# Attention scores on two 64-row halves of TensorE, with keys and queries stacked by way of DRAM

## The chip, the core and the metric

The kernel runs on one core of one Trainium2 chip. The metric is device time in microseconds (us) of one execution. A core has TensorE (PE in the profile; PEld is its weight load), VectorE (DVE), ScalarE (ACT), GpSimd (POOL) and SyncE (SP), which work from instruction streams of their own and wait for each other by semaphores.

## What is computed

A block of three layers on `x` (32 batches, 64 queries, 128 channels) and a context `ctx` (32 batches, 1601 keys, 96 channels). The change touches the first layer only, a cross attention with 16 heads of 8 channels:

```python
q = (query @ Wq + bq).reshape(B, Nq, H, D).transpose(0, 2, 1, 3)
k = (key_value @ Wk + bk).reshape(B, Nkv, H, D).transpose(0, 2, 1, 3)
v = (key_value @ Wv + bv).reshape(B, Nkv, H, D).transpose(0, 2, 1, 3)
attn = jnp.einsum('bhqd,bhkd->bhqk', q, k) * scale
attn = jax.nn.softmax(jnp.clip(attn, -CLAMP, CLAMP), axis=-1)
x = jnp.einsum('bhqk,bhkd->bqhd', attn, v).reshape(B, Nq, Cq)
return x @ Wo + bo
```

Its `query` is the layer norm of `x`. A gated linear attention with a feed-forward part and a slot layer follow.

## The kernel before

The attention runs over 32 batches, two to a turn of the loop (`u` is 0 for an even batch, 1 for an odd one; `pe_body`, `act_batch`, `dve_body`). A batch has its 1601 keys in 13 blocks of 128 (the last has 65). Scores are computed with keys in the rows of the result and head and query in its 1024 columns, so that a block's exponential is one ScalarE instruction on two PSUM banks.

Scores need more than one float16 product. Each float32 key and query is split into a high and a low float16 part (`dve_keys`, L347 and L349, `k_parts`; `q_parts`). The contraction stacks four copies of 32 channels (four heads): keys high, low, high, low against queries high, high, low, low. It is 128 rows deep, and one matmul covers four heads, 256 columns. To keep heads apart, `q_blocks` (L384, GpSimd) multiplies the stacked queries by a mask into `q_bd`. A block has four such matmuls, `pe_scores` (L433). The stacking crosses partitions, so DMAs do it: `stack_keys` (L360) issues 16 transfers of 32 partitions for every batch on SP's queue, and `stack_queries` (L365) issues 16 once, half on SP's queue and half on ScalarE's.

The order on TensorE is written out by hand. Step `i` of a batch is: scores of block `i+1` (in the last step, block 0 of the next batch); what `TURNS` lists for this step, which is keys (`pe_keys`, L330) in steps 0 to 2 and values (`pe_values`, L338) in steps 4 to 10, both for the next batch; in steps 3 and 11 of an even batch a gather (`pe_finish`, L378) of the two batches before; then `pe_pv` (L403), the exponentials of block `i` times the values, as float32 matmuls on four strips of 32 columns. A float32 matmul shows as two instructions in the trace.

Waits that matter here: scores of block `i+1` wait for the exponential of block `i-1` (two buffers in PSUM), the exponential (L470) waits for the scores and for PV of two blocks before, PV waits for its exponential. Scores of block 0 also wait for `k_stacked` (all 16 transfers) and `q_ready` (GpSimd's blocks). VectorE turns the keys of the next batch from PSUM in steps 0 to 3, waiting ahead of the first chunk for `k_stacked` of the batch before; SP starts `stack_keys` when the fourth chunk is done. SP also loads the context of the batch after next (L689), issued once the last values of the next batch are computed. Ahead of the loop, GpSimd waits for `q_stacked` before it builds the first blocks, and the 4 MB load of later weights (L684) is issued on SP behind the queries' transfers.

Of the kernel before, what the change touches and what calls it, by code (L numbers as in the profile page):

```python
# [14 lines left out]
F16 = mybir.dt.float16  # L15
I32 = mybir.dt.int32
ALU = mybir.AluOpType
# [3 lines left out]
P = 128  # L21
B, NQ, C = 32, 64, 128
NKV, CKV = 1601, 96
# [13 lines left out]
KCH = [(c * CH, min(CH, NKV - c * CH)) for c in range(-(-NKV // CH))]  # L37
KBL = [(i * P, min(P, NKV - i * P)) for i in range(NB)]
V_COPIES = 12
NSTACK = 16  # L40
UNITS = len(KCH) + 4


# [10 lines left out]
def pack():  # L54

    first = [("x_wq", C, C), ("x_wk", CKV, C), ("x_wv", CKV, C), ("centre", P, P), ("mean", P, SUBS[""] * 32),
             ("pick", P, NC * SUBS[""]),
             ("head_mask", P, H), ("row_mask", P, 4), ("bias_a", P, 4)]
    second = [("sel_num", P, 4 * P), ("sel_den", P, 4 * P), ("ident", P, P), ("ones", P, P), ("x_wo", C, C),
              ("g_wq", C, C), ("g_wk", C, C), ("g_wv", C, C), ("spread", 3 * 2 * H, 2 * P),  # L60
              ("g_wg1", C, P), ("g_wg2", P, C),
              ("g_wog", C, C), ("g_wo", C, C), ("w_gate", C, HID), ("w_up", C, HID), ("w_down", C, 4 * C),
              ("head_sum", P, D * P), ("head_centre", P, P), ("head_mean", P, SUBS["head_"] * 32),
              ("head_back", P, NC * SUBS["head_"] * P),
              ("bias_b", P, 21), ("w1x", C, P),
              ("w1s", C, P), ("w2", P, SLOTS), ("b2", P, SLOTS), ("wih", C, 3 * C), ("whh", C, 3 * C),
              ("s_wq", C, P), ("s_wk", C, P), ("s_wv", C, C), ("s_wvp", C, C), ("s_wo", C, C),
              ("slots", C, SLOTS)]
    where, widths = {}, []
    for a, group in enumerate((first, second)):  # L70
# [14 lines left out]
def perceiver(nc, x_t, ctx_t, w_a, w_b, out_t):  # L85
    with ExitStack() as stack:
# [42 lines left out]
        def halves(cols):  # L129
            return carve(cols // 2).bitcast(F16)  # L130
# [8 lines left out]
        v_sb = [carve(NB * PAIRS * 32).rearrange("p (n h m) -> p n h m", n=NB, h=PAIRS) for _ in range(2)]  # L139

        q_stack = halves(4 * TOK).rearrange("p (g t) -> p g t", g=4)
        q_bd = [halves(H * NQ).rearrange("p (g h q) -> p g h q", g=4, h=4) for _ in range(2)]
        p_start = used[0]
        p_sb = [carve(H * NQ) for _ in range(2)]
        o_sb = carve(4 * P)
# [22 lines left out]
        real_all = small[:, 940:1004]  # L168
        real_min = small[:, 452:453]


        class Signals(dict):

# [167 lines left out]
        def dve_keys(dve, c, bank, stacked, high):  # L341

            k0, n = KCH[c]
            hi, lo = k_parts[:, 0, k0:k0 + n], k_parts[:, 1, k0:k0 + n]
            if stacked is not None and c == 0:
                dve.wait_ge(s["k_stacked"], stacked)
            V.tensor_scalar(hi, ps[:, bank, 0:n], bias("x_bk"), None, ALU.add).then_inc(s["k_high"], 1)  # L347
            dve.wait_ge(s["k_high"], high)
            V.scalar_tensor_tensor(lo, ps[:, bank, 0:n], bias("x_bk"), hi, ALU.add, ALU.subtract)\  # L349
                .then_inc(s["turn_out"], 1)  # L350

        def g_keys(c):
            k0, n = KCH[c]
            return V.tensor_scalar(gk_sb[:, k0:k0 + n], ps[:, c, 0:n], bias("x_bk"), None, ALU.add)

        def stack_keys(queue, u):

            for g in range(4):
                for c in range(4):
                    queue.dma_start(k_stack[u][32 * c:32 * c + 32, g, :], k_parts[32 * g:32 * g + 32, c % 2, :])\  # L360
                        .then_inc(s["k_stacked"], 16)

        def stack_queries(queue, g):
            for c in range(4):
                queue.dma_start(q_stack[32 * c:32 * c + 32, g, :], q_parts[32 * g:32 * g + 32, c // 2, :])\  # L365
                    .then_inc(s["q_stacked"], 16)

        def dve_values(u, g, bank):
# [12 lines left out]

        def q_blocks(b, u):

            return G.tensor_tensor(q_bd[u], q_stack[:, :, bass.ds(b * NQ, NQ)].unsqueeze(2).broadcast_to([P, 4, 4, NQ]),  # L384
                                   w("row_mask").unsqueeze(1).unsqueeze(3).broadcast_to([P, 4, 4, NQ]), ALU.mult)

        def g_q_blocks(b):
            return G.tensor_tensor(gq_bd.rearrange("p (h q) -> p h q", h=H),
# [35 lines left out]
        def pe_scores(pe, b, u, i):  # L424

            n, par = NB * b + i, (NB * u + i) % 2
            if i == 0:
                pe.wait_ge(s["q_ready"], b + 1)
                pe.wait_ge(s["k_stacked"], 16 * NSTACK * (b + 1))
            pe.wait_ge(s["exp_done"], n + 1)  # L430
            k0, rows = KBL[i]
            for g in range(4):
                mm = PE.matmul(ps[0:rows, 2 * par + g // 2, (g % 2) * 256:(g % 2 + 1) * 256],  # L433
                               k_stack[u][:, g, k0:k0 + rows],
                               q_bd[u][:, g, :, :].rearrange("p h q -> p (h q)"), start=True, stop=True)
            mm.then_inc(s["score_ps"], 1)

        def pe_gather(pe, j, kind):
# [48 lines left out]
        def dve_body(dve, j, first=False, last=False):  # L487
            for u in range(2):
                b = 2 * j + u
                for i in range(UNITS):  # L490
                    if last and u == 1:
                        break
                    dve.wait_ge(s["turn_ps"], turn(b, i) + 1)
                    if i < 4:
                        dve_keys(dve, i, 6 + i % 2, 16 * NSTACK * (b + 1), 4 * (b + 1) + i + 1)
                    else:
                        dve_values(1 - u, i % 4, 6 + i % 2).then_inc(s["turn_out"], 1)
                if u == 0 and not first:
                    dve_gather(dve, j - 1)
                dve.wait_ge(s["pv_done"], NB * b + NB + 2)  # L500
                V.tensor_copy(o_sb.rearrange("p (i u q) -> p i u q", i=4, u=2)[:, :, u, :],  # L501
                              ps[:, 4 + u, 0:2 * P].rearrange("p (i q) -> p i q", i=4)).then_inc(s["acc_out"], 1)
            if last:
                dve_gather(dve, j)
# [168 lines left out]
        @block.sync  # L673
        def _(sp):
            sp.dma_start(WA[:, :], w_a).then_inc(s["wa_in"], 16)
            sp.dma_start(ctx_sb[0], ctx_t[0, :, :]).then_inc(ctx_in[0], 16)
            sp.dma_start(X[:, :], x_t).then_inc(s["x_in"], 16)
            sp.dma_start(ctx_sb[1], ctx_t[1, :, :]).then_inc(ctx_in[1], 16)
            sp.wait_ge(s["turn_out"], 4 + 2)
            stack_keys(nc.sync, 0)  # L680
            sp.wait_ge(s["q_low"], NC)
            for g in range(2):
                stack_queries(nc.sync, g)
            sp.dma_start(WB[:, :], w_b).then_inc(s["wb_in"], 16)  # L684
            with sp.Fori(0, HALF - 1) as j:
                for u in range(2):

                    sp.wait_ge(s["turn_ps"], UNITS * (2 * j + u) + 8)
                    sp.dma_start(ctx_sb[u], ctx_t[bass.ds(2 * j + u + 2, 1), :, :].rearrange("a c k -> (a c) k"))\  # L689
                        .then_inc(ctx_in[u], 16)  # L690
                    sp.wait_ge(s["turn_out"], UNITS * (2 * j + u) + 8 + 4 + 2)
                    stack_keys(nc.sync, 1 - u)
            sp.wait_ge(s["turn_out"], UNITS * (B - 2) + 8 + 4 + 2)
            stack_keys(nc.sync, 1)
            sp.wait_ge(s["flag_ready"], 1)
            f = sp.value_load(flag[0:1, 0:1])
            with sp.If(f < P):
                with sp.Fori(0, B) as b:
                    g_load(sp, b)

            sp.wait_ge(s["gla_step"], 2 + 3 * NC)
            for k in range(4):
                for a in range(3):
                    sp.dma_start(v_stack[k][32 * a:32 * a + 32, :], v_parts[a][32 * k:32 * k + 32, :])\
                        .then_inc(s["v_stacked"], 16)
            for c in range(NC):
                sp.wait_ge(s["final"], c + 1)
                sp.dma_start(out_t[:, c * CH:(c + 1) * CH], chunk(AT, c)).then_inc(s["out_done"], 16)
            sp.wait_ge(s["out_done"], 16 * NC)

        @block.gpsimd
        def _(pool):
            for u in range(2):
# [1 line left out]
            pool.wait_ge(s["wa_in"], 16)  # L715
            G.tensor_copy(back.rearrange("p (k n) -> p k n", n=P),
                          w("pick").unsqueeze(2).broadcast_to([P, NC * SUBS[""], P])).then_inc(s["back_set"], 1)
            pool.wait_ge(s["q_stacked"], 16 * NSTACK)
            with pool.Fori(0, HALF) as j:
                for u in range(2):  # L720
                    pool.wait_ge(s["q_free"], 2 * j + u + 1)
# [203 lines left out]
        def _(act):  # L925
# [3 lines left out]
            for c in range(NC):  # L929
                act.wait_ge(s["q_sb"], c + 1)  # L930
                A.copy(chunk(q_parts[:, 0, :], c), chunk(QT, c)).then_inc(s["q_high"], 1)
            act.wait_ge(s["q_low"], NC)
            for g in range(2, 4):
                stack_queries(nc.scalar, g)
            with act.Fori(0, HALF) as j:
                for u in range(2):
                    act_batch(act, j, u)
# [409 lines left out]
```

## Time and profile before

| what | value |
|---|---|
| median of 3 runs | 1058.42 us (1055.46 to 1058.47) |
| span of the profiled execution | 1053.3 us |
| granted TensorE clock, mean over the span | 0.959 |
| TensorE busy | 953.0 us |
| ScalarE busy | 536.2 us |
| VectorE busy | 484.8 us |
| GpSimd busy | 119.2 us |
| the attention loop, first to last scores | 46 to 723 us |

The span runs from the first to the last instruction of one execution; the times are of executions that also hold what lies around it. Busy times are sums over a whole engine and say nothing of which engine another one waits for; that is read in a stretch. "L433" is line 433 of the kernel. Matmuls overlap, so how far their starts lie apart tells what one costs in a row of them, and the duration of one tells how long it took from start to end. "x4" counts instructions that one line of a timeline merges.

### The profile page before, as it was taken

Reading aid. Unit: us, or ns where it says so; the run is one execution under the profiler, and the core shown is the slowest. Engines: PE = TensorE matmul, PEld = TensorE weight load, DVE = VectorE, ACT = ScalarE, POOL = GpSimd, SP = SyncE. Lnnn points to the kernel's source line nnn. Section 1 sums busy time; section 2 is a strip of 40 time slices with the busy share of each in tenths; the row PEclk is TensorE's granted clock in tenths of the full one; section 3 lists DMA queues with packets and bytes.
Section 4 is the critical chain, followed back from the end, with each engine's and each line's share of the span. In section 5 each row is a group of like instructions: output and inputs, shape, how many; then the busy total and the mean of one; then the engine's idle time right before and its main releaser. Section 6 shows DMA issues by size and latency. Waiting matters only on the chain.

```text
span 1053.3 us, 26216 instructions
## 1 busy us (share of the span) xinstructions
PE 953.0 (90%) x10766; PEld 624.1 (59%) x10766; DVE 484.8 (46%) x788; ACT 536.2 (51%) x571; POOL 119.2 (11%) x70
## 2 busy tenths in 40 slices
PE   7499999999999999999999999997966667995977
PEld 4267766776667767776677667764622225455465
DVE  4333434334434344334433443431759966344754
ACT  1256666666666666666666656665340021232433
POOL 1100001000100010001000100000015642001000
PEclk9799999999999999999999999998987899997989
DMA  5744443454344433544344434420020000000001
GB/s 162 243 109 118 106 121 86 104 122 114 88 104 110 118 96 93 121 109 105 93 111 115 109 86 118 111 68 3 1 60 0 0 1 0 1 1 1 0 1 40
DMA packets 30546, 82.98 MB, mean 79 GB/s; under 512 B 9264, under 2 KB 9264, under 8 KB 30256
## 3 DMA queue, kind: packets, MB, share of 16 engines
q1 hardware_dynamic: 30128, 81.44, 31.0%
q10 hardware_dynamic: 384, 1.05, 0.4%
q8 instruction: 25, 0.41, 0.2%
q14 instruction: 9, 0.07, 0.0%
HBM read 25.27 MB, written 1.05 MB: 25 GB/s over the span
## 4 chain that ended last, share of the span: by engine, by line
PE 80%; DVE 10%; issue 6%; POOL 1%; SPq 1%; DMA 1%; ACT 1%; DVEq 0%; POOLq 0%
PE PS L403 22%; PE PS L433 21%; PE PS L330 9%; PE PS L338 9%; PE PS L222 3%; PE PS L378 3%; PE PS L608 2%; DVE arena L1117 2%; PE PS L230 2%; PE PS L209 2%; DVE arena L1109 1%; PE PS L816 1%; PE PS L822 1%; PE PS L818 1%; SPq L360 1%
## 5 line engine op out<-in xcount | busy, mean ns | idle before, releaser
L470 ACT ACTIVATE arena<-PS 128x1024 f32<-128x1024 f32 (+1 forms) x416 | 424.3, 1024 | 240.9 <-PE PS L433 237.0
L433 PE MATMUL PS<-arena 128*128 128x256 f16 (+1 forms) x1664 | 258.8, 278 | 13.9 <-issue 13.5
L403 PE MATMUL PS<-arena 128*32 128x128 f32 x6656 | 268.4, 278 | 0.5 <-ACT arena L470 0.5
L403 PEld LDWEIGHTS PS<-arena 128*32 128x32 f32 x6656 | 156.9, 109 | 98.9 <-issue 45.5
L370 DVE COPY arena<-PS 128x512 f32<-128x512 f32 (+1 forms) x128 | 75.5, 591 | 291.8 <-PE PS L338 291.8
L433 PEld LDWEIGHTS PS<-arena 128*128 128x128 f16 (+1 forms) x1664 | 132.4, 100 | 106.1 <-issue 93.5
L384 POOL TENSOR_TENSOR arena<-arena,WA 128x1024 f16<-128x1024 f32 x32 | 60.6, 1896 | 623.3 <-PE PS L403 585.1
L338 PE MATMUL PS<-WA,arena 96*128 96x128 f32 (+1 forms) x832 | 128.4, 274 | 1.6 <-DVE QT L1044 1.6
L330 PE MATMUL PS<-arena,WA 96*128 96x512 f32 (+1 forms) x256 | 109.7, 533 | 6.4 <-DMA arena<-ctx_t 6.4
L338 PEld LDWEIGHTS PS<-WA,arena 96*128 96x128 f32 (+1 forms) x832 | 108.8, 187 | 5.3 <-DVE QT L1044 2.5
L347 DVE TENSOR_SCALAR arena<-PS,WA 128x512 f16<-128x512 f32 (+1 forms) x128 | 80.5, 629 | 50.8 <-PE PS L330 35.9
L349 DVE SCALAR_TENSOR_TENSOR arena<-PS,WA,arena 128x512 f16<-128x512 f32 (+1 forms) x128 | 81.4, 636 | 4.5
L330 PEld LDWEIGHTS PS<-arena,WA 96*128 96x128 f32 x256 | 43.0, 198 | 27.9 <-issue 23.5
L608 PE MATMUL PS<-arena,WB 128*128 128x512 f32 x96 | 42.9, 597 | 2.0 <-DVE arena L1126 1.4
L968 ACT COPY arena<-PS 128x512 f32<-128x512 f32 x4 | 2.2, 587 | 81.9 <-PE PS L633 81.9
L501 DVE COPY arena<-PS 128x256 f32<-128x256 f32 x32 | 13.6, 425 | 60.4 <-PE PS L403 58.5
L1117 DVE TENSOR_TENSOR_SCAN arena<-arena 128x2048 f32<-128x2048 f32 x8 | 39.3, 4909 | 0.3
L222 PE MATMUL PS<-stat,back 128*128 128x128 f32 x224 | 28.2, 289 | 10.9 <-DVE stat L262 5.5
L633 PE MATMUL PS<-arena,WB 128*128 128x512 f32 x32 | 22.4, 822 | 15.8 <-DVE arena L598 14.5
L222 PEld LDWEIGHTS PS<-stat,back 128*128 128x128 f32 x224 | 27.1, 202 | 12.3 <-DVE stat L262 6.4
L633 PE MATMUL PS<-AT,WB 128*128 128x512 f32 x32 | 22.2, 822 | 13.3 <-DVE AT L598 12.8
L378 PE MATMUL PS<-arena,WB 128*128 128x128 f32 x256 | 33.7, 275 | 0.5 <-DVE arena L501 0.5
(182 smaller groups left out, 699.3 us busy)
## 6 DMA issues: line engine op xcount, KB each, us to landing
arena<-arena SPq DMA_DIRECT2D x512, 100.1 KB, 2.2
arena<-ctx_t SPq DMA_DIRECT2D x32, 600.4 KB, 4.4
WB<-w_b SPq DMA_DIRECT2D x1, 4106.5 KB, 15.3
arena<-arena SPq DMA_DIRECT2D x20, 128.0 KB, 2.6
X<-x_t SPq DMA_DIRECT2D x1, 1024.0 KB, 7.3
arena<-arena ACTq DMA_DIRECT2D x8, 128.0 KB, 4.9
out_t<-AT SPq DMA_DIRECT2D x4, 256.0 KB, 2.3
WA<-w_a SPq DMA_DIRECT2D x1, 340.0 KB, 3.1
```

The costliest lines, as they stand in the source:

```text
L222: mm = PE.matmul(ps[:, bank, k * n:(k + 1) * n], matrix[:, at:at + P], stats[:, 0:n], start=True, stop=True)
L330: return PE.matmul(ps[:, bank, 0:n], w("x_wk"), ctx_sb[u][:, k0:k0 + n], start=True, stop=True)
L338: mm = PE.matmul(ps[0:n, bank, o:o + P], ctx_sb[u][:, k0:k0 + n], w("x_wv"), start=True, stop=True)
L347: V.tensor_scalar(hi, ps[:, bank, 0:n], bias("x_bk"), None, ALU.add).then_inc(s["k_high"], 1)
L349: V.scalar_tensor_tensor(lo, ps[:, bank, 0:n], bias("x_bk"), hi, ALU.add, ALU.subtract)\
L370: return V.tensor_copy(v_sb[u][0:rows, 4 * g:4 * g + n, :, 0:16], ps[0:rows, bank, 0:n * P].rearrange("p (n h m) -> p n h m", n=n, h=PAIRS))
L378: mm = PE.matmul(ps[:, bank, at:at + width], w(("sel_num", "sel_den")[k])[:, i * P:(i + 1) * P], o[:, i * width:(i + 1) * width], start=(i ...
L384: return G.tensor_tensor(q_bd[u], q_stack[:, :, bass.ds(b * NQ, NQ)].unsqueeze(2).broadcast_to([P, 4, 4, NQ]), w("row_mask").unsqueeze(1). ...
L403: mm = PE.matmul(ps[32 * c:32 * c + 32, 4 + u, r * P:(r + 1) * P], v_sb[u][0:rows, i, h, :], p_sb[par][0:rows, h * P:(h + 1) * P], start=( ...
L433: mm = PE.matmul(ps[0:rows, 2 * par + g // 2, (g % 2) * 256:(g % 2 + 1) * 256], k_stack[u][:, g, k0:k0 + rows], q_bd[u][:, g, :, :].rearra ...
L470: A.activation(p_sb[par][0:rows, :].rearrange("p (a n) -> p a n", a=2), ps[0:rows, 2 * par:2 * par + 2, :], ACT.Exp).then_inc(s["exp_done" ...
L608: PE.matmul(ps[0:rows, banks + c, :], weight, chunk(src, c), start=True, stop=True)\
```

## The change

Scores are computed by eight matmuls a block in place of four. Each takes 64 rows of the array and 128 columns (two heads): half 0 (rows 0 to 63) holds heads 0 to 7 and writes the first of the two PSUM banks, half 1 heads 8 to 15 and the second. A stack is now four copies of 16 channels. For that the channels of keys and queries are put into another order on the host (`turned`, in the weights, biases and `head_mask`), and `row_mask` and `q_bd` have half the columns.

The stacking goes through two DRAM scratches. `store_keys` writes `k_parts` in two transfers, SP waits for them (`k_stored`), and `stack_keys` reads it back in four transfers of 32 partitions. Queries likewise: two stores, a wait, four loads on SP's queue and four on ScalarE's. VectorE's wait ahead of a batch's keys is now for `k_stored`.

```diff
@@ perceiver
+        k_turn = nc.dram_tensor("k_turn", (2, 2, 2, 64, NKV), F16).ap()
+        q_turn = nc.dram_tensor("q_turn", (2, 2, 64, TOK), F16).ap()
@@ dve_keys
             if stacked is not None and c == 0:
-                dve.wait_ge(s["k_stacked"], stacked)
+                dve.wait_ge(s["k_stored"], stacked)
@@ stacking
+        def store_keys(queue, u):
+            for half in range(2):
+                queue.dma_start(k_turn[u, half].rearrange("a p k -> p a k"), k_parts[64 * half:64 * half + 64, :, :])\
+                    .then_inc(s["k_stored"], 16)
         def stack_keys(queue, u):
-            for g in range(4):
-                for c in range(4):
-                    queue.dma_start(k_stack[u][32 * c:32 * c + 32, g, :], k_parts[32 * g:32 * g + 32, c % 2, :])\
+            for half in range(2):
+                rows = k_turn[u, half].rearrange("a (x g) k -> (a x) (g k)", g=4)
+                for c in range(2):
+                    at = 64 * half + 32 * c
+                    queue.dma_start(k_stack[u][at:at + 32, :, :].rearrange("p g k -> p (g k)"), rows)\
                         .then_inc(s["k_stacked"], 16)
-        def stack_queries(queue, g):
+        def store_queries(queue):
+            for half in range(2):
+                queue.dma_start(q_turn[half].rearrange("a p t -> p a t"), q_parts[64 * half:64 * half + 64, :, :])\
+                    .then_inc(s["q_stored"], 16)
+        def stack_queries(queue, half):
+            rows = q_turn[half].rearrange("a (x g) t -> a x (g t)", g=4)
             for c in range(4):
-                queue.dma_start(q_stack[32 * c:32 * c + 32, g, :], q_parts[32 * g:32 * g + 32, c // 2, :])\
+                at = 64 * half + 16 * c
+                queue.dma_start(q_stack[at:at + 16, :, :].rearrange("p g t -> p (g t)"), rows[c // 2])\
                     .then_inc(s["q_stacked"], 16)
@@ q_blocks
-            return G.tensor_tensor(q_bd[u], q_stack[:, :, bass.ds(b * NQ, NQ)].unsqueeze(2).broadcast_to([P, 4, 4, NQ]),
-                                   w("row_mask").unsqueeze(1).unsqueeze(3).broadcast_to([P, 4, 4, NQ]), ALU.mult)
+            return G.tensor_tensor(q_bd[u], q_stack[:, :, bass.ds(b * NQ, NQ)].unsqueeze(2).broadcast_to([P, 4, 2, NQ]),
+                                   w("row_mask").unsqueeze(1).unsqueeze(3).broadcast_to([P, 4, 2, NQ]), ALU.mult)
@@ pe_scores
             for g in range(4):
-                mm = PE.matmul(ps[0:rows, 2 * par + g // 2, (g % 2) * 256:(g % 2 + 1) * 256],
-                               k_stack[u][:, g, k0:k0 + rows],
-                               q_bd[u][:, g, :, :].rearrange("p h q -> p (h q)"), start=True, stop=True)
+                for half in range(2):
+                    part = slice(64 * half, 64 * half + 64)
+                    mm = PE.matmul(ps[0:rows, 2 * par + half, g * P:(g + 1) * P],
+                                   k_stack[u][part, g, k0:k0 + rows],
+                                   q_bd[u][part, g, :, :].rearrange("p e q -> p (e q)"), start=True, stop=True)
@@ SP, in the loop (and likewise ahead of it and for the last batch)
                     sp.wait_ge(s["turn_out"], UNITS * (2 * j + u) + 8 + 4 + 2)
+                    store_keys(nc.sync, 1 - u)
+                    sp.wait_ge(s["k_stored"], 32 * (2 * j + u + 2))
                     stack_keys(nc.sync, 1 - u)
@@ SP, ahead of the loop
             sp.wait_ge(s["q_low"], NC)
-            for g in range(2):
-                stack_queries(nc.sync, g)
+            store_queries(nc.sync)
+            sp.wait_ge(s["q_stored"], 32)
+            stack_queries(nc.sync, 0)
@@ ScalarE, ahead of the loop
-            act.wait_ge(s["q_low"], NC)
-            for g in range(2, 4):
-                stack_queries(nc.scalar, g)
+            act.wait_ge(s["q_stored"], 32)
+            stack_queries(nc.scalar, 1)
```

## Rows read from the trace of the kernel before

**Rows 1.** The page: shares of the chain that ended last, by engine.

```profile
PE 80%; DVE 10%; issue 6%; POOL 1%; SPq 1%; DMA 1%; ACT 1%; DVEq 0%; POOLq 0%
```

**Rows 2.** Windows of one even and one odd batch, from step 0's scores on.

```profile
390.42:412.52 22.10, 22.10 (x315) 15.66 (x311) 9.12 (x17) 14.34 (x15) 1.90 (x1) 1.00 0.45 108
412.52:432.80 20.28, 20.28 (x298) 13.72 (x294) 7.94 (x15) 13.36 (x14) 1.90 (x1) 1.00 0.43 102
```

**Rows 3.** Timeline, a step with values: start us, us, engine, line, operation.

```profile
400.15 0.62 PE L433 MATMUL PS<-arena 128*128 128x256 f16 x4
...
400.60 0.61 PE L338 MATMUL PS<-WA,arena 96*128 96x128 f32 x4
...
401.14 0.65 PE L403 MATMUL PS<-arena 128*32 128x128 f32 x16
...
401.72 0.62 PE L433 MATMUL PS<-arena 128*128 128x256 f16 x4
```

**Rows 4.** Timeline in windows so narrow that last starts of groups show.

```profile
400.49 0.27 PE L433 MATMUL PS<-arena 128*128 128x256 f16 x1
...
400.94 0.28 PE L338 MATMUL PS<-WA,arena 96*128 96x128 f32 x1
...
401.50 0.29 PE L403 MATMUL PS<-arena 128*32 128x128 f32 x4
```

**Rows 5.** Matmuls of three lines: ns min/median/max (400 to 402; L378: 724 to 728).

```profile
L403 PE MATMUL PS<-arena x24: 269/272/297, 399.8 to 401.5; 128*32 128x128 f32 x24
...
L433 PE MATMUL PS<-arena x7: 273/275/283, 400.1 to 401.9; 128*128 128x256 f16 x7
...
L378 PE MATMUL PS<-arena,WB x16: 273/274/377, 725.6 to 727.3; 128*128 128x128 f32 x16
```

**Rows 6.** Timeline, two steps of the last batch.

```profile
714.06 2.15 ACT L470 ACTIVATE arena<-PS 128x1024 f32<-128x1024 f32 x2 [0.16 <-PE PS L433]
...
715.13 0.65 PE L403 MATMUL PS<-arena 128*32 128x128 f32 x16
...
715.71 0.62 PE L433 MATMUL PS<-arena 128*128 128x256 f16 x4
...
716.37 2.15 ACT L470 ACTIVATE arena<-PS 128x1024 f32<-128x1024 f32 x2 [0.16 <-PE PS L433]
```

**Rows 7.** Timeline, scores at the end of the even and the odd batch.

```profile
411.39 0.62 PE L433 MATMUL PS<-arena 128*128 128x256 f16 x4
...
412.52 0.62 PE L433 MATMUL PS<-arena 128*128 128x256 f16 x4
...
429.22 0.62 PE L433 MATMUL PS<-arena 128*128 128x256 f16 x4
...
430.57 0.64 PE L433 MATMUL PS<-arena 128*65 128x256 f16 x4
...
431.71 0.62 PE L433 MATMUL PS<-arena 128*128 128x256 f16 x4
...
432.90 0.50 PE L433 MATMUL PS<-arena 128*128 128x256 f16 x3
```

**Rows 8.** SP's timeline in the odd batch, and the page's DMA issues (KB each, us to landing).

```profile
419.10 10.07 SPq L360 DMA_DIRECT2D arena<-arena  x16
...
arena<-arena SPq DMA_DIRECT2D x512, 100.1 KB, 2.2
arena<-ctx_t SPq DMA_DIRECT2D x32, 600.4 KB, 4.4
WB<-w_b SPq DMA_DIRECT2D x1, 4106.5 KB, 15.3
...
out_t<-AT SPq DMA_DIRECT2D x4, 256.0 KB, 2.3
```

**Rows 9.** Timeline ahead of the loop: queries' transfers, GpSimd's first blocks.

```profile
32.13 5.91 ACTq L365 DMA_DIRECT2D arena<-arena  x8
...
43.99 3.75 POOL L384 TENSOR_TENSOR arena<-arena,WA 128x1024 f16<-128x1024 f32 x2 [38.19 <-DMA arena<-arena]
```

More of the change, by code:

```diff
@@ L39 @@
 V_COPIES = 12
-NSTACK = 16
+K_COPIES = 4
+Q_COPIES = 8
 UNITS = len(KCH) + 4
@@ L57, in pack @@
              ("pick", P, NC * SUBS[""]),
-             ("head_mask", P, H), ("row_mask", P, 4), ("bias_a", P, 4)]
+             ("head_mask", P, H), ("row_mask", P, 2), ("bias_a", P, 4)]
     second = [("sel_num", P, 4 * P), ("sel_den", P, 4 * P), ("ident", P, P), ("ones", P, P), ("x_wo", C, C),
@@ L141, in perceiver @@
         q_stack = halves(4 * TOK).rearrange("p (g t) -> p g t", g=4)
-        q_bd = [halves(H * NQ).rearrange("p (g h q) -> p g h q", g=4, h=4) for _ in range(2)]
+        q_bd = [halves(PAIRS * NQ).rearrange("p (g e q) -> p g e q", g=4, e=2) for _ in range(2)]
         p_start = used[0]
@@ L428, in pe_scores @@
                 pe.wait_ge(s["q_ready"], b + 1)
-                pe.wait_ge(s["k_stacked"], 16 * NSTACK * (b + 1))
+                pe.wait_ge(s["k_stacked"], 16 * K_COPIES * (b + 1))
             pe.wait_ge(s["exp_done"], n + 1)
@@ L494, in dve_body @@
                     if i < 4:
-                        dve_keys(dve, i, 6 + i % 2, 16 * NSTACK * (b + 1), 4 * (b + 1) + i + 1)
+                        dve_keys(dve, i, 6 + i % 2, 32 * (b + 1), 4 * (b + 1) + i + 1)
                     else:
@@ L679, in _ @@
             sp.wait_ge(s["turn_out"], 4 + 2)
+            store_keys(nc.sync, 0)
+            sp.wait_ge(s["k_stored"], 32)
             stack_keys(nc.sync, 0)
             sp.wait_ge(s["q_low"], NC)
-            for g in range(2):
-                stack_queries(nc.sync, g)
+            store_queries(nc.sync)
+            sp.wait_ge(s["q_stored"], 32)
+            stack_queries(nc.sync, 0)
             sp.dma_start(WB[:, :], w_b).then_inc(s["wb_in"], 16)
@@ L691, in _ @@
                     sp.wait_ge(s["turn_out"], UNITS * (2 * j + u) + 8 + 4 + 2)
+                    store_keys(nc.sync, 1 - u)
+                    sp.wait_ge(s["k_stored"], 32 * (2 * j + u + 2))
                     stack_keys(nc.sync, 1 - u)
             sp.wait_ge(s["turn_out"], UNITS * (B - 2) + 8 + 4 + 2)
+            store_keys(nc.sync, 1)
+            sp.wait_ge(s["k_stored"], 32 * B)
             stack_keys(nc.sync, 1)
@@ L717, in _ @@
                           w("pick").unsqueeze(2).broadcast_to([P, NC * SUBS[""], P])).then_inc(s["back_set"], 1)
-            pool.wait_ge(s["q_stacked"], 16 * NSTACK)
+            pool.wait_ge(s["q_stacked"], 16 * Q_COPIES)
             with pool.Fori(0, HALF) as j:
@@ L1276 @@
     mask = (head[:, None] == np.arange(H)[None, :]).astype(np.float32)
+    turned = np.arange(P).reshape(2, 4, 16).transpose(0, 2, 1).reshape(P)
     sel_num, sel_den = np.zeros((P, 4, P), np.float32), np.zeros((P, 4, P), np.float32)
@@ L1303 @@
     bih, bhh = f("bih").reshape(3, C), f("bhh").reshape(3, C)
-    cols = dict(x_bq=i["L0_xattn_bq"], x_bk=i["L0_xattn_bk"], x_bv=i["L0_xattn_bv"], x_bo=i["L0_xattn_bo"],
+    cols = dict(x_bq=i["L0_xattn_bq"][turned], x_bk=i["L0_xattn_bk"][turned], x_bv=i["L0_xattn_bv"], x_bo=i["L0_xattn_bo"],
                 scale1=a("scale1"), scale2=a("scale2"), bg1=a("bg1"), bg2=a("bg2"), bog=a("bog"), b1=f("b1"),
@@ L1316 @@
     mats = dict(
-        x_wq=i["L0_xattn_Wq"], x_wk=i["L0_xattn_Wk"], x_wv=i["L0_xattn_Wv"], x_wo=i["L0_xattn_Wo"],
+        x_wq=i["L0_xattn_Wq"][:, turned], x_wk=i["L0_xattn_Wk"][:, turned], x_wv=i["L0_xattn_Wv"], x_wo=i["L0_xattn_Wo"],
         centre=np.eye(P, dtype=np.float32) - np.float32(1.0 / C), mean=mean.reshape(P, -1),
         pick=pick.reshape(P, -1), head_centre=np.eye(P, dtype=np.float32) - same * np.float32(1.0 / D),
-        head_mean=head_mean.reshape(P, -1), head_back=head_back.reshape(P, -1), head_mask=mask,
-        row_mask=mask[:32, :4][np.arange(P) % 32], bias_a=columns(BIAS_A),
+        head_mean=head_mean.reshape(P, -1), head_back=head_back.reshape(P, -1), head_mask=mask[turned],
+        row_mask=mask[:16, :2][np.arange(P) % 16], bias_a=columns(BIAS_A),
         sel_num=sel_num.reshape(P, -1), sel_den=sel_den.reshape(P, -1), ident=np.eye(P, dtype=np.float32),
```

## The prediction, made before the changed kernel was run

> **What bounds the kernel now.** I read the page first. the chain of work that ended last is 80% TensorE and 1% DMA [rows 1]. I then cut the attention loop into its batches. The windows of one batch of each parity (22.10 us with the two gather steps, 20.28 us without) show TensorE busy for the whole of both, ScalarE for 13 to 14 us, VectorE for 8 to 9 us, at a granted clock of 1.00 [rows 2]. So a TensorE stretch that gets shorter shows in the time until another chain takes over. Third, one ordinary step in order of time (four score matmuls, four instructions of values, sixteen of probabilities times values, "PV"): it runs 400.15 to 401.72, 1.57 us, with no wait; 0.45 of it are scores, 0.54 values, 0.58 PV [rows 3].
>
> Of the 13 steps of a batch, those with no keys, values or gather between scores and PV are the bare ones: one in an even batch (the last step), three in an odd one (the fourth and the last two), and all of the last batch. The other 12 and 10 are mixed. With 16 even batches and 15 odd ones ahead of the last, that is 16 x 12 + 15 x 10 = 342 mixed steps.
>
> **Scores: 4 matmuls of 128 rows x 256 columns become 8 of 64 rows x 128.** Starts in one mode lie 0.11 us apart for 256 columns (400.49 to 400.60) [rows 3, 4]. If the halves run side by side, four pairs of 128 columns take half of that: 4 x 0.055 = 0.22, and about 0.24 with the stagger and the first load, against 0.455: a gain of 0.215 us a step. The nearest row for side by side is PV, where four matmuls on four column strips start together: the last four start at 401.50, sixteen take 0.58 us in all, so four take as long as one (4 x 0.11 = 0.44, plus the changes of shape below) [rows 3, 4]. It is for columns, not rows. Bounds: 0.24 (perfect pairs) and 0.46 (pairs in turn). I take 0.24, as nothing in the halves shares a bank: half 0 writes the one, half 1 the other.
>
> **The change of shape.** Between the last values matmul (start 400.94, would be through 0.11 later) and the first of PV (401.14) lie 0.20 us, so 0.09 are lost; from the last PV start (401.50) to scores (401.72) again 0.2 [rows 3, 4]. From scores to values, both on the undivided array, nothing is lost (0.11). And the first matmul after a change waits for its own weights, which could not be loaded ahead: PV's longest is 297 ns against a median of 272, scores' 283 against 275, and a gather matmul that starts cold 377 against 274, so 25 ns for a 32-column float32 load, 8 for the float16 one, 103 for a 128-column float32 one [rows 5]. In the new kernel scores sit on half arrays, and keys, values and gathers behind them on the whole one. That is one more change in each mixed step: 0.09 + 0.10 = 0.19 to 0.20 us. No row shows it between row halves; bounds are 0 and 0.20. I take 0.20, the figure of the only changes that the trace has. The Trainium skill says the same in general, "TensorEngine Tiling (Array Packing)", Key Properties: changing the tiling mode, not just the tile, drains TensorE, and it lists halves of rows among the modes; by it the mixed steps gain nothing.
>
> So a mixed step goes from 0.455 to 0.24 + 0.20 = 0.44 of scores and change: 0.01 less, within what I can size, counted as 0. Each 10 ns of error there is 342 x 0.01 = 3.4 us.
>
> **Bare steps** keep their number of changes and get the gain, if ScalarE lets them. Its loop is read in the last batch, where all steps are bare: two steps take 716.37 - 714.06 = 2.31 us, of which two exponentials 2.15 with the gap between them; PV follows the end of one by 0.05 (715.08 to 715.13), scores start 0.58 later (715.71), and the exponential starts 0.66 after its scores start [rows 6]. With scores 0.215 shorter the loop through one exponential is 1.02 + 0.05 + 0.58 + 0.44 = 2.09 for two steps, 1.05 each; I put the step at 1.06 against 1.155. Twelve such steps in the last batch: -1.1 us.
> - Even batch, last step: 1.13 (411.39 to 412.52) [rows 7]. Behind a long gather step ScalarE is ahead, so it gets all: -0.22. Times 16: -3.5.
> - Odd batch, fourth step: -0.22, since its exponential is ready 1.5 us after its scores started and TensorE arrives 1.6 after.
> - Odd batch, last three: scores at 429.22, 430.57, 431.71, 432.90, so 3.68 us [rows 7]. New: second scores +1.34, third +2.24, where the exponential of the second ends at 1.34 + 0.44 + 1.02 = 2.80; PV waits for it instead of starting at 2.58, ends its 0.57 at 3.42: -0.26. So ScalarE takes 0.2 us of each odd batch back. Odd batches: 15 x 0.48 = -7.2.
>
> Sum in the loop: -1.1 - 3.5 - 7.2 = -11.8 us.
>
> **Keys through DRAM.** Now: 16 transfers of 100.1 KB, issued by SP in 10.07 us from 419.10, landing 2.2 after issue, so all there by at most 431.4, and scores of the next batch want them at 431.71: no wait, little slack. In an even batch there are two more microseconds [rows 7, 8]. New: two stores to DRAM (410 KB each), a wait on SP, four loads of 410 KB; nothing is queued behind that wait on SP but the loads and the next context load, which is wanted a batch later. Moving 500 KB more (context load, 4.4 against 2.2) cost 2.2 us, 227 GB/s; the output store of 256 KB takes 2.3 [rows 8]. Store: 0.6 for the second issue + 2.3 + up to 564 KB / 227 = 2.5, so 3.2 to 5.4. Load: 2.2 + 1540 KB at 227 (6.8) down to 5.7 at 268 (4106.5 KB of weights in 15.3), so 7.9 to 9.0. Together, with SP's restart, 11.2 to 14.5 us; there are 12.61 - 0.26 = 12.35 in an odd batch, some 14.3 in an even one. I take 12.3, in time, by a hair. At 14.5 the wait is 2.15 x 15 + 0.2 x 16 = 35 us. VectorE's wait ahead of new keys now ends with the stores, sooner than with all 16 transfers; it was not late before, so 0.
>
> **Queries through DRAM** happen once and are exposed: the transfers start at 32.13, and GpSimd, which builds the first blocks, starts at 43.99 [rows 9]: 11.9 us. New: store 1049 KB, 4.0 to 6.4 us; load 2097 KB, 9.0 to 10.3; so 1.1 to 4.8 more, less 0.95 since GpSimd's blocks are half as large (3.75 for two now). ScalarE waits for the stores too and has nothing else to do. The weight load of 4 MB goes out behind them and is wanted only after the first two batches. I take +1.2. Reordered weights, biases and masks are host work: 0. GpSimd's later blocks are ready a batch ahead: 0.
>
> **Sum.** 1053.3 - 11.8 + 1.2 = 1042.7 us of span. The median of the three times, 1058.4, lies 5.1 above the span of the profiled execution; with the same 5.1: 1048.
>
> **Rivals.**
> - Changing between half and whole rows is free or cheap. For it: the two halves use the same columns, and no row shows the price. Against: every change that the trace has costs 0.2. If only the drain (0.09) is paid, mixed steps gain 0.12 x 342 = 40 us, but the keys are then wanted 1.1 us sooner in odd batches and arrive 1.0 late: 15 back, so 1048 - 25 = 1023. If it is free, 73 gained and about 30 given back to late keys: 1005; with the fast end of the transfers 985.
> - The keys come late, the other side of the sum: the two-hop transfer replaces sixteen independent ones, and scores of the next batch wait. It decides from 12.35 us on. At 14.5: 1048 + 35 = 1083. For it: the slack now is 0.3 us in odd batches by the bounds above. Against: four issues instead of sixteen.
> - The halves don't run side by side (loads of the one hold the other up, or the matmuls go in turn): scores stay at 0.46 and the extra change is paid, 342 x 0.20 = 68 and the bare steps' 12 lost: 1048 + 80 = 1128. The change would then not do what it says. Half overlapped, 0.30, is 342 x 0.06 = 20 more: 1068. Against: PV's four strips. The Trainium skill, "TensorE: Matmul & The Clock Gate", Part 3, gives 3.07 times for four row strips, not 4; by that efficiency a pair would be 0.07 us instead of 0.055, scores 0.29 and the sum about 1065, an estimate from that page alone.
>
> **How the numbers follow.** Forecast as summed 0.42 (own range 1040 to 1055); cheap change of shape 0.23; late keys 0.17; no or half pairing 0.13; the costs just cancelling, 0.05. Faster by over 0.3% (about 3 us, what a measurement of this kernel can tell from no change) gets the first two less a tail, 0.63; within 0.3% 0.10; slower 0.27. The range 995 to 1085 leaves out the free change with fast transfers (0.07) and no pairing (0.10) and little of late keys.
>
> **What would show it.** Eight scores matmuls: starts in pairs a few ns apart, pairs 0.055 us apart. Values matmuls: first one some 0.2 us after the last scores pair and longer than the others by 0.1; ordinary step still 1.56 to 1.58. Bare steps of an odd batch 0.9 in the fourth, ScalarE named as what ends PV's wait in the last. No TensorE wait on a DMA in odd batches; one of 1 to 2 us there means late keys. A step of 1.36 means the free change, 1.78 no pairing. The forecast is wrong if the ordinary step moves by more than 0.03.

## The result, and the profile after

| | median of the runs | ratio to before, 95% interval | span profiled | granted clock |
|---|---|---|---|---|
| before | 1056.94 us (4 runs) | | 1053.3 us | 0.959 |
| changed | 1196.64 us (4 runs) | 1.1273 (1.1203 to 1.1343) | 1193.8 us | 0.858 |

One of the changed kernel's four runs was a slow one (1207.82 us, granted clock 0.844); it is in the median and left out of the ratio. The change makes the kernel 13% slower. The forecast was 1048, with a range that ended at 1085. Of the 140.5 us of span, 14.6 come ahead of the first scores (60.6 instead of 46.0), 124.0 in the loop from first to last scores (800.7 instead of 676.7) and 1.9 behind it.

The page's chain that ended last, by engine and by line, answers to [rows 1]. DMA had 1% of it and now has 22%, all but a little of that the two hops of the keys:

```profile
PE 51%; DMA 22%; DVE 15%; issue 8%; SPq 3%; ACT 1%; DVEq 0%
DMA arena<-k_turn 14%; PE PS L423 11%; PE PS L335 10%; DMA k_turn<-arena 7%; PE PS L455 7%; PE PS L343 5%; DVE arena L1145 3%; DVE arena L352 3%; PE PS L227 3%; DVE arena L1137 3%; PE PS L398 3%; PE PS L630 2%; SPq L373 2%; PE PS L235 2%; PE PS L214 1%
```

A step with values, the timeline that answers to [rows 3] (scores are now L455, values L343, PV L423):

```profile
405.99 0.41 PE L455 MATMUL PS<-arena 64*128 64x128 f16 x8
406.32 0.71 PE L343 MATMUL PS<-WA,arena 96*128 96x128 f32 x4
406.96 0.65 PE L423 MATMUL PS<-arena 128*32 128x128 f32 x16
...
407.54 0.41 PE L455 MATMUL PS<-arena 64*128 64x128 f16 x8
```

And the durations in that stretch (ns min/median/max), as in [rows 5]:

```profile
L343 PE MATMUL PS<-WA,arena x4: 275/275/377, 406.3 to 406.8; 96*128 96x128 f32 x4
...
L455 PE MATMUL PS<-arena x16: 216/218/228, 405.1 to 406.2; 64*128 64x128 f16 x16
```

TensorE did here what the prediction said. From the start of the scores to the start of the values it is 0.33 in place of 0.45, from values to PV 0.64 in place of 0.54: the first values matmul is longer than its fellows by 102 ns, its weights in the open. The step is 1.55 in place of 1.57.

The loss stands at the border of the batches. One odd batch's SP and TensorE, then the even batch behind it:

```profile
452.44 1.24 SPq L364 DMA_DIRECT2D k_turn<-arena  x2
457.79 1.71 SPq L373 DMA_DIRECT2D arena<-k_turn  x4
...
463.84 0.65 PE L423 MATMUL PS<-arena 128*32 128x128 f32 x16
467.72 0.61 PE L455 MATMUL PS<-arena 64*128 64x128 f16 x8 [3.23 <-DMA arena<-k_turn]
```

```profile
445.87:467.70 21.83, 18.62 (x326) 11.92 (x322) 7.59 (x13) 13.91 (x14) 1.04 (x1) 0.98 0.58 131
467.70:479.40 11.70, 11.68 (x92) 5.50 (x96) 4.98 (x8) 3.73 (x4) 1.04 (x1) 0.50 0.08 20
479.40:496.20 16.80, 16.59 (x298) 11.93 (x294) 4.48 (x10) 10.05 (x11) 0.00 (x0) 0.96 0.79 182
```

The columns are those of [rows 2]. Stores go out at 452.44, loads 5.35 us later, and the next batch's scores start 9.93 us after that: a trip of 15.3 us. TensorE stands idle for 3.23 of them. And, which no step of the prediction has, the granted clock falls within the last microsecond of this wait and is 0.50 of full speed (1.2 GHz) from 467.7 to 479.4. The keys of the batch behind it are computed in that stretch, so their stores go out late too (480.00, that is 10.7 us after the first scores of its step 0 at 469.27, where it is 6.6 in the odd batch shown). In the whole loop the clock is down for 239 us; before it was for 8.

DMA issues (KB each, us to landing), as in [rows 8], and GpSimd's first blocks, as in [rows 9]:

```profile
arena<-k_turn SPq DMA_DIRECT2D x128, 400.2 KB, 6.3
k_turn<-arena SPq DMA_DIRECT2D x64, 400.2 KB, 4.4
...
arena<-q_turn SPq DMA_DIRECT2D x4, 256.0 KB, 11.9
```

```profile
32.34 1.24 SPq L378 DMA_DIRECT2D q_turn<-arena  x2
38.78 1.70 SPq L385 DMA_DIRECT2D arena<-q_turn  x4
...
59.41 2.04 POOL L404 TENSOR_TENSOR arena<-arena,WA 128x512 f16<-128x512 f32 x2 [53.05 <-DMA arena<-q_turn]
```

### The profile page after: what moved, and what is told of

Its sections match the earlier page's. It is cut to its first block, busy times and chain, and to the rows that moved or that the text cites. A ratio compares the mean times of both kernels' runs of the same rounds, so it can differ in the third digit from the quotient of the medians.

```text
span 1193.8 us, 29248 instructions
## 1 busy us (share of the span) xinstructions
PE 1027.8 (86%) x12430; PEld 632.2 (53%) x12430; DVE 489.3 (41%) x788; ACT 534.1 (45%) x571; POOL 93.0 (8%) x70
## 4 chain that ended last, share of the span: by engine, by line
PE 51%; DMA 22%; DVE 15%; issue 8%; SPq 3%; ACT 1%; DVEq 0%
DMA arena<-k_turn 14%; PE PS L423 11%; PE PS L335 10%; DMA k_turn<-arena 7%; PE PS L455 7%; PE PS L343 5%; DVE arena L1145 3%; DVE arena L352 3%; PE PS L227 3%; DVE arena L1137 3%; PE PS L398 3%; PE PS L630 2%; SPq L373 2%; PE PS L235 2%; PE PS L214 1%
## 5 line engine op out<-in xcount | busy, mean ns | idle before, releaser
L423 PE MATMUL PS<-arena 128*32 128x128 f32 x6656 | 297.8, 301 | 2.0 <-ACT arena L492 2.0
L455 PE MATMUL PS<-arena 64*128 64x128 f16 (+1 forms) x3328 | 183.9, 235 | 77.6 <-DMA arena<-k_turn 47.2
L423 PEld LDWEIGHTS PS<-arena 128*32 128x32 f32 x6656 | 172.2, 117 | 119.6 <-issue 51.9
L455 PEld LDWEIGHTS PS<-arena 64*128 64x128 f16 (+1 forms) x3328 | 105.7, 102 | 172.9 <-issue 136.4
L335 PE MATMUL PS<-arena,WA 96*128 96x512 f32 (+1 forms) x256 | 162.4, 751 | 6.7 <-DMA arena<-ctx_t 6.7
L343 PE MATMUL PS<-WA,arena 96*128 96x128 f32 (+1 forms) x832 | 150.6, 302 | 1.6 <-DVE QT L1072 1.6
L343 PEld LDWEIGHTS PS<-WA,arena 96*128 96x128 f32 (+1 forms) x832 | 107.2, 187 | 26.0 <-DVE QT L1072 2.5
L404 POOL TENSOR_TENSOR arena<-arena,WA 128x512 f16<-128x512 f32 x32 | 34.3, 1074 | 781.6 <-PE PS L423 728.6
L335 PEld LDWEIGHTS PS<-arena,WA 96*128 96x128 f32 x256 | 55.1, 252 | 48.3 <-issue 39.7
L398 PE MATMUL PS<-arena,WB 128*128 128x128 f32 x256 | 45.0, 330 | 0.5 <-DVE arena L523 0.5
L398 PEld LDWEIGHTS PS<-arena,WB 128*128 128x128 f32 x256 | 38.2, 229 | 4.6 <-issue 1.7
L227 PEld LDWEIGHTS PS<-stat,back 128*128 128x128 f32 x224 | 27.1, 202 | 12.3 <-DVE stat L267 6.4
```

What stands on the lines that cost most here:

```text
L227: mm = PE.matmul(ps[:, bank, k * n:(k + 1) * n], matrix[:, at:at + P], stats[:, 0:n], start=True, stop=True)
L335: return PE.matmul(ps[:, bank, 0:n], w("x_wk"), ctx_sb[u][:, k0:k0 + n], start=True, stop=True)
L343: mm = PE.matmul(ps[0:n, bank, o:o + P], ctx_sb[u][:, k0:k0 + n], w("x_wv"), start=True, stop=True)
L398: mm = PE.matmul(ps[:, bank, at:at + width], w(("sel_num", "sel_den")[k])[:, i * P:(i + 1) * P], o[:, i * width:(i + 1) * width], start=(i ...
L423: mm = PE.matmul(ps[32 * c:32 * c + 32, 4 + u, r * P:(r + 1) * P], v_sb[u][0:rows, i, h, :], p_sb[par][0:rows, h * P:(h + 1) * P], start=( ...
L455: mm = PE.matmul(ps[0:rows, 2 * par + half, g * P:(g + 1) * P], k_stack[u][part, g, k0:k0 + rows], q_bd[u][part, g, :, :].rearrange("p e q ...
```

## The experiments

Two theories stood against each other at first. "Late keys": the half arrays are as good as forecast, the trip through DRAM is too long and its waits cost clock as well. "The half arrays cost": matmuls on half arrays make the clock fall by themselves. Each ratio is to the kernel before on the same chip (medians 1055.03, 1055.49 and 1056.14 us). Where TensorE's waits are listed, the three numbers are the total in us, how many, and the longest.

### Keys stacked once

```diff
@@ pe_scores
-                pe.wait_ge(s["k_stacked"], 16 * K_COPIES * (b + 1))
+                pe.wait_ge(s["k_stacked"], 2 * 16 * K_COPIES)
@@ SP
             stack_keys(nc.sync, 0)
+            stack_keys(nc.sync, 1)
...
-                    store_keys(nc.sync, 1 - u)
-                    sp.wait_ge(s["k_stored"], 32 * (2 * j + u + 2))
-                    stack_keys(nc.sync, 1 - u)
```

> The changed kernel with the keys of batch 0 stored and stacked once ahead of the loop for both buffers; no key is stored or stacked in the loop (the 31 later batches score against batch 0's keys, so this part of the work is left out). Queries still go through DRAM. Theory 'late keys': the half-array scores themselves save what the bare steps promise (some 12 us against the kernel before in the loop), no TensorE wait at the batch border, granted clock back to about 0.95, the start still 15 us or more later than before; so about 1060 us, within 1050 to 1070. Rival 'the half arrays cost': half-array matmuls make the granted clock fall by themselves; the clock stays near 0.86 and the time above 1120 us.

Measured: 1051.21 us, ratio 0.9968 (0.9954 to 0.9981), clock 0.943. An odd batch takes 19.70 us, an even one 21.61 (20.39 and 22.10 before), the loop 657.6 with 14 us of it at half clock; the first scores come at 61.7. This kernel leaves out the stacking of keys for 31 of the 32 batches. The windows of the whole loop, of the kernel before, the changed one and this one:

```profile
46.00:723.00 677.00, 674.97 (x9582) 464.26 (x9582) 263.80 (x478) 442.41 (x430) 58.61 (x31) 0.99 0.43 107
60.60:861.30 800.70, 747.90 (x11240) 470.32 (x11240) 268.22 (x478) 440.17 (x430) 33.14 (x31) 0.85 0.52 122
61.70:719.40 657.70, 653.12 (x11240) 427.14 (x11242) 263.88 (x478) 438.86 (x430) 34.04 (x31) 0.99 0.11 32
```

So the half arrays are innocent, of the time and of the clock. Without the keys' transfers they save 19.1 us in the loop, and 143.1 of the changed kernel's 800.7 come from moving keys. The windows split these: TensorE is idle for 52.8 us of the changed loop and for 4.6 here, which is 48; the other 95 is work that takes longer (747.9 us busy against 653.1).

### Half arrays with direct transfers

One transfer may take every fourth partition on both sides, so the halves' order can be made without DRAM:

```diff
+            for a in range(2):
+                for c in range(2):
+                    for g in range(4):
+                        queue.dma_start(k_stack[u][2 * a + c:P:4, g, :], k_parts[g:P:4, a, :])\
+                            .then_inc(s["k_stacked"], 16)
...
-        row_mask=mask[:16, :2][np.arange(P) % 16], bias_a=columns(BIAS_A),
+        row_mask=mask[:16, :2][np.arange(P) % 64 // 4], bias_a=columns(BIAS_A),
```

> Half-array scores as changed, but keys and queries stacked directly from SBUF to SBUF in 16 transfers each, as in the kernel before (rows of a half ordered so that one transfer takes every fourth partition on both sides); nothing goes through DRAM. Theory 'late keys': 16 issues of 0.63 us plus 2 us landing are 12 us against 12 us available in an odd batch, so no wait or one below 0.5 us; clock about 0.95; start as before; about 1045 us, within 1038 to 1052. Rival 'the half arrays cost': above 1120 us with the clock near 0.86.

Measured: 1038.09 us, ratio 0.9848 (0.9816 to 0.988), at the edge of what was expected: faster than both kernels. Loop 664.6 us, first scores at 40.1. TensorE's waits from 100 us to the last scores:

```profile
PE PS L408 <- ACT arena L477: 3.4, 17, 0.2
PE PS L440 <- DMA arena<-arena: 1.8, 1, 1.8
PE PS L408 <- DVE AT L490: 0.3, 1, 0.3
```

From 100 us on one wait for keys is left (another wait ahead of scores, of 1.4 us, stands at 85 us), and ScalarE's 0.2 us at the end of an odd batch.

### Whole arrays with keys through DRAM

```diff
+            for c in range(4):
+                queue.dma_start(k_stack[u][32 * c:32 * c + 32, :, :].rearrange("p g k -> p (g k)"),
+                                k_turn[u, c % 2].rearrange("(y g) k -> y (g k)", g=4)).then_inc(s["k_stacked"], 16)
```

> The kernel before, whole-array scores of four matmuls, with its keys alone sent through DRAM (two stores, a wait, four loads of 32 partitions); queries stay direct. Theory 'late keys': the trip takes about 15 us from the stores' issue, 12.6 and 14.4 are there; TensorE waits about 2.6 us in an odd batch and 0.8 in an even one, and the clock falls for a time after the longer wait; 1110 to 1170 us. Rival 'the half arrays cost': as fast as the kernel before, 1057 us, within 1050 to 1065.

Measured: 1149.81 us, ratio 1.0893 (1.0869 to 1.0917). The trip alone makes the old kernel 9% slower; in one odd batch it takes 15.1 us from the stores (426.31) to the next scores (441.45). TensorE's waits for keys, and the window of the loop:

```profile
PE PS L441 <- DMA arena<-k_turn: 52.3, 28, 4.0
...
49.30:816.80 767.50, 708.11 (x9579) 475.57 (x9580) 265.20 (x478) 443.60 (x430) 58.60 (x31) 0.95 0.55 127
```

Its loop is 90.8 us longer than before (767.5), with 82 us at half clock, where the half-array kernel lost 143 with 239. The waits in sum are not the difference: TensorE is idle for 59.4 us here and for 52.8 in the changed kernel. What they are followed by is: TensorE's work takes 33 us longer here than before (708.1 against 675.0), and in the changed kernel 95 us longer than with keys stacked once. In odd batches the changed kernel does wait longer, mostly 2.9 to 3.5 us against 2.3 to 2.9 here, as its shorter steps leave less time for the same trip; here nearly every even batch waits too, by about 1 us.

### Loads spread over all partitions

```diff
-                    queue.dma_start(k_stack[u][at:at + 32, :, :].rearrange("p g k -> p (g k)"), rows)\
+                    queue.dma_start(k_stack[u][2 * a + c:P:4, :, :].rearrange("p g k -> p (g k)"),
+                                    k_turn[u, a].rearrange("(r g) k -> r (g k)", g=4)).then_inc(s["k_stacked"], 16)
```

> The changed kernel with the same four loads of the same size per batch, but each lands on 32 partitions spread over all 128 (every fourth) instead of 32 adjacent ones; queries likewise in four loads of 512 KB. Theory 'adjacent partitions': a packet of 12.8 KB takes 0.99 us because sixteen DMA engines write to the same 32 partitions; spread it falls to 0.5 to 0.6 us, the trip to about 11 us, the waits at the batch border go, the start gets shorter by some 5 us: 1045 to 1065 us. Rival 'DMA engine or DRAM read rate': packets stay near 0.99 us and the time within 2% of the changed kernel's 1197.

Measured: 1084.86 us, ratio 1.0307 (1.0272 to 1.0343). 112 us of the 140 come back with the same number of loads and the same bytes. The DMA queue of SP, before this edit and with it (MB, then the time of all packets as a share of 16 engines' span), each with its loads' landing:

```profile
q1 hardware_dynamic: 20944, 108.70, 38.7%
...
arena<-k_turn SPq DMA_DIRECT2D x128, 400.2 KB, 6.3
```

```profile
q1 hardware_dynamic: 20912, 108.70, 33.8%
...
arena<-k_turn SPq DMA_DIRECT2D x128, 400.2 KB, 4.8
```

In the records of single packets, one of 12.8 KB takes 480 ns at the median and took 988. The mechanism is as expected, the size was missed: the loads take 7.6 and 8.0 us in two odd batches in place of 9.9, but the stores are no shorter (4.5 us to landing), so the trip is 13.0 and 13.4 us (438.78 to 451.76, 480.88 to 494.23), still over the 12 that are there. First scores come at 48.8 us, in place of 60.6.

### Busy through the wait

```diff
+                        for _ in range((3, 13)[u]):
+                            PE.matmul(ps[:, 6, :], q_parts[:, 0, 0:P], q_parts[:, 1, 0:CH], start=True, stop=True)
                         pe_scores(pe, b + 1, 1 - u, 0)
```

> The changed kernel with extra float16 matmuls of 128 x 512 put ahead of the wait for the next batch's keys, 3 at the end of an even batch and 13 (some 2.8 us at full clock) at the end of an odd one; they write to a PSUM bank that is free there and their result is never read, so they are pure extra work. Theory 'the waits also cost clock': of the 143 us by which the loop is longer than that with keys stacked once (800.7 against 657.6), the waits themselves are some 3.2 + 0.8 us a pair of batches, 60 us; the rest is matmuls at half clock after them. With TensorE busy through the wait the clock stays up, the pair of batches takes some 46 us in place of 51, and the kernel gets faster for doing more: 1105 to 1145 us. Rival 'the trip alone sets the pace' (the next batch's keys start from the wait anyway, and the half clock is hidden in it): 1185 us or more.

Measured: 1125.22 us, ratio 1.0654 (1.0601 to 1.0708). Some 240 matmuls more, whose results nothing reads, make the changed kernel some 70 us faster; the loop goes from 800.7 to 731. The window from 60 to 780 us:

```profile
60.00:780.00 720.00, 706.72 (x11243) 443.94 (x11240) 264.29 (x478) 429.13 (x420) 31.38 (x31) 0.98 0.58 135
```

The clock in the loop is 0.98 where it was 0.85, with the same transfers. So of the 143 us that the keys cost, the low clock after the waits adds 70, and 73 stay with the clock up. That isn't the 95 and 48 of the windows above, because work at full clock leaves the transfers less time to hide in: here TensorE spends 58 us on the extra matmuls and 14 idle.

### The halves in turn

```diff
-            for g in range(4):
-                for half in range(2):
+            for half in range(2):
+                for g in range(4):
```

> The half-array kernel with direct transfers (1038 us) with the loop over halves outside the loop over g: four matmuls on rows 0 to 63, then four on rows 64 to 127; the same eight matmuls, other order. Theory 'pairs': only neighbours on different halves run side by side, so scores take some 0.45 us in place of 0.245 and the mixed step 1.75 in place of 1.555: 342 x 0.2 = 68 us more, and some in the bare steps, 1100 to 1115 us. Rival 'the halves work from queues of their own, order is free': within 1% of 1038 us.

Measured: 1039.32 us, ratio 0.9848 (0.9799 to 0.9898): the order makes no difference, and what I expected of it was wrong. Four matmuls of one half are queued ahead of the other's, and yet two start within 30 ns, as a window at the start of scores shows (it doesn't tell of which half each is):

```profile
407.78 0.24 PE L440 MATMUL PS<-arena 64*128 64x128 f16 x2
```

All eight take as long as in pairs (407.78 to the values at 408.13, 0.35 us), which they could not one half after the other, at 0.055 us a matmul.

### Whole arrays, stepped transfers

```diff
-                    queue.dma_start(k_stack[u][32 * c:32 * c + 32, g, :], k_parts[32 * g:32 * g + 32, c % 2, :])\
+                    queue.dma_start(k_stack[u][c:P:4, g, :], k_parts[g:P:4, c % 2, :])\
```

> The kernel before, whole-array scores, with its 16 direct transfers of keys and of queries changed to take and write every fourth partition in place of 32 adjacent ones (channels reordered on the host to match). It parts the 17 us of the half-array kernel with direct transfers into its two causes. Theory 'both': packets of 3.2 KB fall from 0.232 to 0.127 us, which shortens only the exposed start, 46 to 40 us; the loop keeps its 677 us: 1049 us, within 1045 to 1053. Rival 'all of it is the transfers': about 1038 us. Rival 'all of it is the half arrays': 1055 us, no change.

Measured: 1051.41 us, ratio 0.995 (0.9927 to 0.9972). First scores come at 42.7 us in place of 46.0, the loop is 678.9 in the profiled run, the slowest of ten (1055.95). The transfers account for some 5 of the 17 us by which the half-array kernel with direct transfers is faster; the other 12 or 13 are the half arrays'.

### Fewer changes of shape, and the control

```diff
-TURNS = {0: [(0, None), (1, None)], 1: [(2, None)], 2: [(3, None)], 4: [(4, 0)], 5: [(4, 1)], 6: [(5, 0)],
-         7: [(5, 1)], 8: [(6, 0)], 9: [(6, 1)], 10: [(7, None)]}
+TURNS = {0: [(0, None), (1, None)], 1: [(2, None)], 2: [(3, None)], 4: [(4, None)], 6: [(5, None)],
+         8: [(6, None)], 10: [(7, None)]}
```

> The half-array kernel with direct transfers, with the values of the next batch computed by whole banks in steps 4, 6 and 8 in place of half banks in steps 4 to 9; the same matmuls, three mixed steps fewer a batch. Theory 'a change of shape costs 0.2 us in a mixed step': the two mixed steps of 1.56 become one of 1.56 + 0.45 and a bare one of 0.91, 2.92 in place of 3.11; 3 x 31 x 0.19 = 18 us less than 1038: 1016 to 1026 us. Rival 'the change is cheap and the mixed step is long for another reason': within 4 us of 1038.

> The control for the run before: whole-array scores with stepped direct transfers (1051 us) and the same regrouping of the values. Here scores and values share the undivided array, so no change of shape is saved. Theory 'change of shape': two steps of 1.57 become 2.02 and 1.13, no gain: 1048 to 1055 us. Rival 'regrouping helps by itself' (fewer waits, ScalarE): 15 us or more faster, like its partner.

Measured: half arrays 1024.39 us, ratio 0.9715 (0.9681 to 0.9748); whole arrays 1050.01, 0.9943 (0.9921 to 0.9966), against 0.995 without the edit. Two steps of the half-array kernel, then two of the whole-array one:

```profile
410.65 0.41 PE L440 MATMUL PS<-arena 64*128 64x128 f16 x8
410.99 1.16 PE L341 MATMUL PS<-WA,arena 96*128 96x128 f32 x8
412.08 0.65 PE L408 MATMUL PS<-arena 128*32 128x128 f32 x16
412.65 0.41 PE L440 MATMUL PS<-arena 64*128 64x128 f16 x8
412.99 0.65 PE L408 MATMUL PS<-arena 128*32 128x128 f32 x16
413.57 0.41 PE L440 MATMUL PS<-arena 64*128 64x128 f16 x8
```

```profile
412.31 0.62 PE L433 MATMUL PS<-arena 128*128 128x256 f16 x4
412.76 1.05 PE L338 MATMUL PS<-WA,arena 96*128 96x128 f32 x8
413.75 0.65 PE L403 MATMUL PS<-arena 128*32 128x128 f32 x16
414.33 0.62 PE L433 MATMUL PS<-arena 128*128 128x256 f16 x4
414.88 0.65 PE L403 MATMUL PS<-arena 128*32 128x128 f32 x16
415.45 0.62 PE L433 MATMUL PS<-arena 128*128 128x256 f16 x4
```

With halves 2.00 + 0.92 in place of two times 1.555: 0.19 gained. With whole arrays 2.02 + 1.12 in place of two times 1.57: nothing. Three times 0.19 in 31 batches is the 18 us expected; the kernel as a whole gained 14 (1038.09 to 1024.39, and the loop 664.6 to 650.0), within the range expected. The same regrouping pays only where it saves a change of shape, and in a steady step it pays what the prediction took for one, 0.2 us. "TensorEngine Tiling (Array Packing)" of the Trainium skill says it in its Key Properties: a change of the tiling mode drains TensorE; for halves of rows too the trace now agrees.

### The gathers joined to them

```diff
-GATHERS = (3, 11)
+GATHERS = (4, 10)
```

> The half-array kernel with the regrouped values and the gathers moved from steps 3 and 11 of an even batch to steps 4 and 10, where values already make the step mixed: two mixed steps fewer in each of 15 even batches. Theory 'change of shape': 15 x 2 x 0.19 = 6 us less than the run with regrouped values alone, if ScalarE's loop lets the new bare steps through (it may take back 1 to 3 us at the end of the even batch): 1012 to 1022 us. Rival: no faster than that run.

Measured: 1022.5 us, ratio 0.9707 (0.9665 to 0.975). That is just outside the 1012 to 1022 expected, and against the run above the intervals overlap, so no gain can be told. Even batches take 20.93 us in place of 21.05: of the 0.38 saved, ScalarE takes 0.26 back, since the last step waits for the exponential and is 1.18 in place of 0.91. These last two half-array kernels are the fastest here, 3% below before.

## Why the prediction was wrong, point by point

- **Halves side by side: right.** Eight matmuls take the 0.24 us forecast. Mixed step 1.555, forecast 1.56 to 1.58; bare step 0.91, forecast 0.9.
- **Change of shape: right.** 0.09 of drain and 102 ns of open weights; the regrouped values, with their control, price it alone at 0.19 in a steady step.
- **Loop without late keys: undersized.** Forecast -11.8 us, measured -19.1 with keys stacked once. An odd batch saves 0.69 us and not 0.48, an even one 0.49 and not 0.22: I counted mixed steps at 0, where each gives some 0.015, and the step with half as many values more (1.34 to 1.27). (The first even batch has no gathers, so there are 340 mixed steps and not 342; it changes nothing.)
- **Keys through DRAM: the step that failed.** I put the trip at 12.3 us, between 11.2 and 14.5, "in time, by a hair". It took 15.3. The store was at the upper end (5.35 against 5.4). The loads took 9.93 against 7.9 to 9.0: their rate was taken from a context load onto 96 partitions, and four loads onto 32 adjacent partitions each are slower than that. The run with spread partitions shows this (7.6 and 8.0), and that it alone isn't all: with the store at 5.4 its trip is still 13.0 to 13.4. The middle of my own bounds, 12.85, was already past the 12.35 that are there, and I took 12.3 without a reason; the forecast should have been the late keys. By the prediction's own way of pricing, 15.3 us is 2.95 x 15 + 1.0 x 16 = 60 us of waits, near the 73 that the keys still cost with the clock up.
- **The rival "late keys" was priced without the clock.** I gave a wait its own length, 2.15 us per odd batch and 35 us in all. The loop lost 143, and the busy-wait run takes 70 of them back by keeping the clock up. This is the second step that failed, and no term of the sum stood for it. I had read a granted clock of 1.00 in the windows and carried it over as if it were a property of the kernel; TensorE had not waited in them.
- **Queries: undersized.** +1.2 forecast (up to 3.9), +14.6 measured. The store is at its upper bound (6.4); the loads took 20.6 us against 9.0 to 10.3. Each lands on 16 adjacent partitions. With half as many loads onto 32 spread ones the first scores come 11.8 us earlier.
- The signs in the list of what to look for served: a TensorE wait on a DMA in odd batches, and a step that didn't move by more than 0.03.

## What to carry to other kernels

A matmul saving must be looked at together with what feeds it: here shorter steps also shortened the time that a transfer had, and a transfer with 0.3 us of slack is the first thing to price, at the partitions that it really uses. Where TensorE was the bound, waits of about 3 us cost their length and then a stretch at half clock; filling them with matmuls whose results nothing reads was worth 70 us. When two kinds of matmul sit on differently cut arrays, group them: each change that is saved gave 0.19 us in a steady step.

## What the runs showed of the hardware

- Transfers between 32 partitions are faster if these are spread. With every fourth partition, the 16 transfers a batch move the same 81.44 MB, with packet time down from 31.0% of the engines' span in the kernel before to 22.2%, here the page's line of the whole-array run; single packets of 3.2 KB went from 232 to 127 ns.

```profile
q1 hardware_dynamic: 30128, 81.44, 22.2%
```

- It is the partitions written that matter: the run with spread loads steps only these, and stepping the side that is read didn't help by itself. ScalarE's eight transfers of queries go between adjacent partitions on both sides in the kernel before, read every fourth and write adjacent ones in the whole-array kernel with keys through DRAM, and do both in steps in the whole-array kernel with stepped transfers. Their landing in this order (KB each, us):

```profile
arena<-arena ACTq DMA_DIRECT2D x8, 128.0 KB, 4.9
arena<-arena ACTq DMA_DIRECT2D x8, 128.0 KB, 6.6
arena<-arena ACTq DMA_DIRECT2D x8, 128.0 KB, 2.3
```

- The two row halves took their matmuls side by side in either order in which the eight were queued (1038.09 and 1039.32 us).
- TensorE's clock fell to half towards the end of the 3.23 us wait at the end of a batch and was there for the 11.70 us shown, though TensorE was busy in all of them. In one and the same kernel such stretches differ: around the wait of 3.49 us that ended at 369.67 the clock was at half for 17.1 us (367.8 to 385.0), after the one of 3.12 us that ended at 420.71 for 3.4 (422.6 to 426.0). Why the whole-array kernel, with nearly the same waits in sum, ran at half clock for only 82 us, and the half-array one for 239, stays open; no run parts the length of the wait from the kind of matmul around it.
